# A layer norm's mean square by a full matrix behind the next q projection, and masks laid by two half-height products

## The diff under test

The one-column matrix of 1/128 becomes a full matrix of 128 x 128. Its product with the squares leaves the mean square on all partitions; it stands behind the q projection of the next iteration, where the spreading transpose stood. The logarithm and exponential act on 128 columns, behind the copy of the projected q and before the load of the Gelu table. The copy of the centred tile is gone: VectorE reads it from PSUM and the factor from SBUF. The mask pattern is held twice on the rows: for all tiles but the first of a layer one product reads rows 0 to 63, the other rows 64 to 127.

```diff
@@ constants @@
+    pattern = np.zeros((P, 2, 2 * W))
+    for r in (0, 2 * W):
+        pattern[r:r + W] = np.concatenate([before, now], 1)[:, None]
+        pattern[r + W:r + 2 * W] = np.concatenate([now, before], 1)[:, None]
+    pattern[2 * W:3 * W, 0] = np.concatenate([now, np.full((W, W), NEG)], 1)
...
+        select[2 * W + row, 1, m] = 1
...
-        "c_ident": f(np.eye(P)), "c_mean": f(np.full((P, 1), 1.0 / C)),
+        "c_ident": f(np.eye(P)), "c_mean": f(np.full((P, P), 1.0 / C)),
@@ scalar @@
                     copied(0, q_proj, q_sin, q_sq, q_copied)
                 if on(n, 3):
 
+                    act.wait_ge(var_ready, n - 2)
+                    act.activation(logv[:, :], bank[:, 6, 3 * P:4 * P], ACT.Ln, bias=eps[:, 0:1]).then_inc(logv_ready, 1)
+                    act.wait_ge(logv_ready, n - 2)
+                    wait(act, xg_ready, n - 3)
+                    act.activation(rstd[:, :], logv[:, :], ACT.Exp, scale=-0.5).then_inc(rstd_ready, 1)
                     act.activation(fetch[:, 0:1], eps[:, 0:1], ACT.Gelu)
...
                     act.wait_ge(xc_ready, n - 1)
-                    wait(act, xg_ready, n - 2)
-                    act.activation(xc[:, :], bank[:, 6, 0:P], ACT.Copy).then_inc(xc_read, 1)
                     wait(act, var_ready, n - 2)
                     act.activation(xsq[:, :], bank[:, 6, 0:P], ACT.Square).then_inc(xsq_ready, 1)
...
-                if on(n, 2):
-
-                    act.wait_ge(var_ready, n - 1)
-                    act.activation(logv[:, :], bank[:, 6, 3 * P:3 * P + 1], ACT.Ln, bias=eps[:, 0:1]).then_inc(logv_ready, 1)
-                    act.wait_ge(logv_ready, n - 1)
-                    wait(act, rb_ready, n - 2)
-                    act.activation(rstd[:, :], logv[:, :], ACT.Exp, scale=-0.5).then_inc(rstd_ready, 1)
@@ tensor @@
-                    pe.wait_ge(rstd_ready, n - 2)
-                    pe.transpose(bank[:, 6, 0:P], rstd.to_broadcast([P, P]), ident[:, :]).then_inc(rb_ready, 1)
+                    pe.wait_ge(xsq_ready, n - 2)
+                    mm(bank[:, 6, 3 * P:4 * P], mean[:, :], xsq[:, :], start=True, stop=True).then_inc(var_ready, 1)
...
                     for odd in range(2):
-                        mm(bank[:, 4 + odd, :], select[:, 1 if ts else 0, :], pattern8[:, :, :], start=True, stop=True)
+                        r = slice(DH * odd, DH * odd + DH) if ts else slice(0, P)
+                        mm(bank[:, 4 + odd, :], select[r, 1 if ts else 0, :], pattern8[r, 1 if ts else 0], start=True, stop=True)
...
-                if on(n, 2):
-                    pe.wait_ge(xsq_ready, n - 1)
-                    pe.wait_ge(xc_read, n - 1)
                 if on(n, 0) and turned_back(t):
 
                     pe.wait_ge(kT_read, 2 * n)
+                    wait(pe, xsq_ready, n - 1)
                     mm(bank[:, 6, P:P + 8 * W], back[:, :], kT[:, 1 - t % 2, :, P:P + W], start=True, stop=True).then_inc(back_ready, 1)
-                if on(n, 2):
-                    mm(bank[:, 6, 3 * P:3 * P + 1], xsq[:, :], mean[:, :], start=True, stop=True).then_inc(var_ready, 1)
@@ vector @@
-                    ve.wait_ge(rb_ready, n - 2)
-                    ve.wait_ge(xc_read, n - 2)
+                    ve.wait_ge(rstd_ready, n - 2)
                     wait(ve, ln_ready, n - 3)
-                    ve.scalar_tensor_tensor(out=xcg[:, :], in0=bank[:, 6, 0:P], scalar=ln_g[:, bass.ds(at(t, l, 3)[1], 1)], in1=xc[:, :],
+                    ve.scalar_tensor_tensor(out=xcg[:, :], in0=bank[:, 6, 0:P], scalar=ln_g[:, bass.ds(at(t, l, 3)[1], 1)], in1=rstd[:, :],
                                             op0=ALU.mult, op1=ALU.mult).then_inc(xg_ready, 1)
```

More of the change, by code:

```diff
@@ L241, in build @@
         centre = sb("centre", [P, P])
-        mean = sb("mean", [P, 1])
+        mean = sb("mean", [P, P])
         one = sb("one", [P, 1])
-        pattern = sb("pattern", [P, 2 * W], BF16)
-        pattern8 = sb("pattern8", [P, 8, 2 * W], BF16)
+        logv = sb("logv", [P, P])
+        rstd = sb("rstd", [P, P])
+        pattern = sb("pattern", [P, 2, 2 * W], BF16)
+        pattern8 = sb("pattern8", [P, 2, 8, 2 * W], BF16)
         select = sb("select", [P, 2, P], BF16)
@@ L302, in build @@
         hT = part(3, P)
-        xc = part(P)
         used[0] = 8192
@@ L321, in build @@
         smax, ssum, rsum = part(H), part(H), part(H)
-        logv, rstd = part(1), part(1)
         xsq, xcg, xn2 = (part(P) for _ in range(3))
@@ L400, in build @@
         qk_ready = sem("qk_ready")
-        rb_ready = sem("rb_ready")
         resid_ready = sem("resid_ready")
@@ L440, in build @@
         x_norm = sem("x_norm")
-        xc_read = sem("xc_read")
         xc_ready = sem("xc_ready")
@@ L654, in _ @@
             for dst, n in ((rot[:, :, :], "rot"), (back[:, :], "back"), (centre[:, :], "centre"), (mean[:, :], "mean"),
-                           (pattern[:, :], "pattern"), (select[:, :, :], "select"),
+                           (pattern[:, :, :], "pattern"), (select[:, :, :], "select"),
                            (trik, "tri_k"), (triq, "tri_q")):
@@ L1022, in _ @@
             pe.wait_ge(tiles_clear, 2)
-            pe.wait_ge(pattern_ready, 1)
+            pe.wait_ge(pattern_ready, 2)
             def it(n, t, l):
@@ L1083, in it @@
                     wait(pe, v_passed, 32 * (n - 2))
-                    mm(bank[:, 4, 0:1], ident[:, :], mean[:, :], start=True, stop=True)
+                    mm(bank[:, 4, 0:1], ident[:, :], mean[:, 0:1], start=True, stop=True)
                     for i in range(8):
@@ L1234, in _ @@
             ve.wait_ge(const_in, 16 * NCONST)
-            ve.tensor_copy(pattern8[:, :, :], pattern[:, :].unsqueeze(1).to_broadcast([P, 8, 2 * W])).then_inc(pattern_ready, 1)
+            for i in range(2):
+                ve.tensor_copy(pattern8[:, i], pattern[:, i:i + 1, :].to_broadcast([P, 8, 2 * W])).then_inc(pattern_ready, 1)
             for b in range(4):
```

## The program it belongs to

```python
def ffn_layer(x, g, bln, W1, b1, W2, b2):
    mu = x.mean(-1, keepdims=True)
    var = ((x - mu) ** 2).mean(-1, keepdims=True)
    xn = (x - mu) / jnp.sqrt(var + 1e-05) * g + bln
    hg = xn @ W1 + b1
    a, gate = jnp.split(hg, 2, -1)
    return a * jax.nn.gelu(gate, approximate=False) @ W2 + b2

# local attention: 16 heads of 64, windows of 32 keys, each looking one window back
mask = (it < jb) | (it > jb + w) | (jb == -1)
sim = jnp.einsum('bhwie,bhwje->bhwij', bq, bk2) * QK_SCALE
sim = jnp.where(mask, -jnp.finfo(sim.dtype).max, sim)

for i in range(6):
    x = attn_layer(shift_tokens(x), Wqkv[i], q_scale[i], k_scale[i], Wo[i]) + x
    x = ffn_layer(shift_tokens(x), ln_g[i], ln_b[i], W1[i], b1[i], W2[i], b2[i]) + x
```

## The kernel as it stood

| what | value |
|---|---|
| time, median of 3 | 2464.79 us (2464.75 to 2466.71) |
| the profiled execution's own time | 2465.46 us |
| its span | 2463.5 us |
| busy: PE, DVE, ACT, POOL | 2239.0, 2055.1, 1697.7, 976.6 us |
| from 700 to 2400 us, busy: PE, DVE, ACT, POOL | 1639.31, 1506.17, 1301.32, 863.71 us of 1700 |
| granted TensorE clock from 700 to 2400 us | 1.00 of full speed |

### One profiled run, no edit

One profiled execution on the slowest core, in us unless ns is written; L12 is line 12 of the kernel. 1 busy time (PEld: TensorE's weight loads), 2 busy tenths in 40 slices (PEclk: granted clock), 3 DMA queues, 4 the chain that ended last, 5 costly groups with the idle time before them and its releaser, 6 DMA issues. The chain is left out here.

```text
span 2463.5 us, 85734 instructions
## 1 busy us (share of the span) xinstructions
PE 2239.0 (91%) x36660; PEld 1443.7 (59%) x36660; DVE 2055.1 (83%) x2724; ACT 1697.7 (69%) x3578; POOL 976.6 (40%) x562
## 2 busy tenths in 40 slices
PE   3699999997699999999999999999999999999994
PEld 2233333332367667677667677777677666677663
DVE  7588777766688888888888898988888888888984
ACT  1245667675477777777777777777777777787773
POOL 2500101000454554554455554554554555455440
PEclk8699999998799999999999999999999999999996
DMA  4500303010011112111211112111121111211110
GB/s 118 60 1 8 36 4 39 2 39 6 18 33 33 29 49 58 28 33 32 54 50 32 28 32 61 45 33 31 30 66 39 30 31 41 60 35 33 28 32 22
DMA packets 69752, 88.75 MB, mean 36 GB/s; under 512 B 23118, under 2 KB 38556, under 8 KB 69356
## 3 DMA queue, kind: packets, MB, share of 16 engines
q1 hardware_dynamic: 63238, 73.44, 12.0%
q0 software_dynamic: 5056, 8.65, 2.7%
q10 hardware_dynamic: 1080, 1.18, 0.4%
HBM read 28.48 MB, written 4.39 MB: 13 GB/s over the span
## 5 line engine op out<-in xcount | busy, mean ns | idle before, releaser
L702 POOL TENSOR_TENSOR arena<-arena 128x1024 f32<-128x1024 f32 x192 | 495.3, 2580 | 228.4 <-ACT arena L784 228.4
L756 ACT ACTIVATE arena<-bank 128x512 f32<-128x512 f32 (+3 forms) x640 | 317.8, 551 | 219.0 <-PE bank L953 126.0
L809 ACT ACTIVATE arena<-bank 128x512 f32<-128x512 f32 x768 | 419.0, 602 | 43.0 <-PE bank L1037 42.8
L1037 PEld LDWEIGHTS bank<-ident,arena 128*128 128x128 f32 x3072 | 338.7, 142 | 178.0 <-issue 113.9
L719 POOL TENSOR_TENSOR arena<-arena 128x1024 f32<-128x1024 f32 x96 | 182.4, 1900 | 628.6 <-ACT arena L784 628.6
L1037 PE MATMUL bank<-ident,arena 128*128 128x128 f32 x3072 | 416.7, 278 | 12.7 <-DVE arena L1398 8.4
L1264 DVE TENSOR_REDUCE arena<-bank 128x1 f32<-128x1024 f32 (+7 forms) x384 | 335.6, 908 | 96.4 <-PE bank L934 54.1
L784 ACT ACTIVATE arena<-bank 128x1024 f32<-128x1024 f32 x192 | 194.9, 1015 | 283.9 <-PE bank L1031 283.9
L1031 PE MATMUL bank<-wqk,arena 128*128 128x512 f32 x768 | 381.8, 620 | 4.9 <-issue 2.7
L1385 DVE TENSOR_REDUCE arena<-arena 128x16 f32<-128x1024 f32 x192 | 233.3, 1215 | 125.5 <-POOL arena L708 120.7
L1378 DVE TENSOR_TENSOR arena<-bank,arena 128x1024 f32<-128x1024 f32 x192 | 234.2, 1220 | 9.1 <-ACT arena L784 6.1
(11 more groups left out here) (157 smaller groups left out, 3529.5 us busy)
## 6 DMA issues: line engine op xcount, KB each, us to landing
arena<-arena SPq DMA_DIRECT2D x768, 64.0 KB, 2.0
arena<-qk_parts POOLq DMA_DIRECT2D x54, 128.0 KB, 9.2
wqk<-in_L_ffn_Wqkv SPq DMA_DIRECT2D x12, 512.0 KB, 3.8
qk_parts<-arena SPq DMA_DIRECT2D x24, 128.0 KB, 3.1
wv<-in_L_ffn_Wqkv SPq DMA_DIRECT2D x6, 512.0 KB, 4.1
wo<-in_L_ffn_Wo SPq DMA_DIRECT2D x6, 512.0 KB, 3.9
w<-in_L_ffn_W SPq DMA_DIRECT2D x6, 341.0 KB, 3.3
out<-x SPq DMA_DIRECT2D x1, 1024.0 KB, 5.1
```

Source lines behind the costliest of these rows:

```text
L702: gp.tensor_tensor(rots[:, s], raw_qk[:, s], tab(l, t, s, 1).to_broadcast([P, H, DH]), ALU.mult).then_inc(done, 1)
L756: act.activation(ring[:, u % 8, lo:QC], bank[:, 4 + u % 3, lo:QC], ACT.Exp, scale=SCALE1).then_inc(exp_done, 1)
L809: act.activation(dst, bank[:, src + b, :].rearrange("p (k t) -> p k t", k=4), ACT.Copy).then_inc(done, 1)
L1037: last = pe.transpose(bank[:, out + b, P * (i % 4):P * (i % 4) + P], src[:, i].rearrange("p h d -> p (h d)"), ident[:, :])
```

## Forecast, written ahead of the run

The prediction took the local stage as bound by both a nearly always busy TensorE and an almost gapless ring through the other engines. From 0.56 us at most and about 0.5 us it counted 0.35 us times 96, 34 us: 2431 us, range 2408 to 2458.

## Measured

New time over old: 0.9887, so faster.

The changed kernel takes 2437.00 us (median of 4 runs, 2434.93 to 2439.30) against 2465.66 us (4 runs): 28.66 us less. The ratio on record is 0.9887 with a 95% interval of 0.9873 to 0.9901 (the two medians alone give 0.9884). That is inside the predicted range, 6 us above the point.

What follows compares the result with a forecast made beforehand.

Steps and rivals of the forecast that it cites:

- The masks are worth some 0.3 us: Local stage, TensorE: two mask products, 0.59 us one after the other, should overlap on half the rows each, saving some 0.3 us.
- TensorE's share of the sum: Local stage: TensorE gives back 0.54 - 0.28 + 0.30 = 0.56 us at most per iteration.
- The ring gets about 0.5 us shorter: Local stage, ScalarE, GpSimd, VectorE and back: logarithm, exponential and centred tile's copy leave ScalarE's stretch, saving about 0.5 us.
- 0.35 us, times 96: Local stage, 96 tiles: TensorE and ring must both shorten, other waits take some; 0.35 us each, 34 us in all.
- two gains: Local stage, per iteration: TensorE gives back 0.56 us at most, the ring about 0.5 us.
- The counter-case: 128-column logarithm and exponential delay the Gelu table load; 0.3 us reaching TensorE per iteration gives 2494 us; slower: chance 0.08.

## Review

### Why the time came out right and the reason did not

**The main cause.** The gain is made in the iterations, about every fourth one, in which TensorE stands still among the values' products of the local attention until its next block of instructions has come in. (An iteration is counted from one softmax exponential to the next; the usual one takes 18.0 us.) In the kernel before, 25 of 90 iterations had such a stall of 1.38 us on average, the output projection then came a microsecond after VectorE was ready for it, and the iteration took 19.31 us. The change took two waits for ScalarE out of TensorE's stream ahead of these products: the wait for the copy of the centred tile, and that of the spreading transpose for the exponential. After it, such an iteration takes 18.24 us; together they exceed 18.0 us by 6.4 us instead of 32.8 us. Other iterations give back some of this, and over 90 iterations the excess falls from 42.5 to 21.2 us. That is 21.3 of the 28.7 us by which the profiled spans differ (2463.5 and 2434.8 us); the rest lies outside the 90 iterations and was not followed. That these waits matter is shown by a kernel with the change's new order on ScalarE and VectorE, its half-height masks and its full product, but with both waits back on idle work, the mean square's product back in front of the q projection, and ScalarE's old stretch refilled by idle work: 1.0032 of before (1.0019 to 1.0045), 29 stalls. Without the wait for the copy it was 0.9912, with 12 stalls, and without either wait 0.9884, with 5. The waits do not act by holding TensorE up: the values' products start 4.91, 4.90 and 4.89 us after the exponential in these three kernels. They act on the transfer of the instruction block that opens late in the products (in their last 96 instructions): at the median it begins 0.1 us after the products with both waits, and 2.9 us ahead of them without the wait for the copy.

**"The masks are worth some 0.3 us" was wrong in its size and in its place on the path.** The two mask products do overlap, but take 0.39 us for 0.59 us, which saves 0.20 us; and the full product of the mean square, put at 0.28 us from four products in a row, took 0.38 us. By these figures TensorE's share of the sum, put at 0.56 us, would have been 0.36 us. But neither counts where it stands: with the masks' part alone the kernel took 0.9997 of before, and with the mean square's part alone 0.9879. The masks come after the output projection in TensorE's order; in the usual iteration TensorE ends the scores 1.05 us before VectorE takes their maxima (14.46 and 15.51 us after the exponential), so what is won there is waited away.

**"The ring gets about 0.5 us shorter" was wrong.** The ring runs from ScalarE's copy of the projected q over GpSimd's rotation and square to VectorE. In the usual iteration the copy does start 0.47 us earlier, 4.46 us after the exponential instead of 4.93. GpSimd's rotation then starts earlier and takes longer, 3.22 instead of 2.80 us, and its square ends at 10.62 instead of 10.66 us. The usual iteration is 18.01 instead of 18.02 us. With ScalarE's old stretch refilled by idle work and the product back in front of the projection, the copy started at 4.89 us, the rotation took 2.80 us, and the usual iteration was 17.99 us. That a unit would finish earlier by what it starts earlier was the step that failed.

**"0.35 us, times 96" came near the total by luck.** The forecast of 2431 us was 6 us off, but from two gains that were not made in the usual iteration. The mean over 90 iterations fell from 18.47 to 18.23 us, 0.24 us each, but no ordinary iteration became shorter. The prediction took one iteration for all of them. The long ones before the change, one of which lay at 1528 to 1540 us in the trace of before with its 1.39 us "issue", and the 31 such waits of the values' products, 36.7 us in total, were not in the sum.

**The counter-case did not happen.** It had logarithm and exponential, now 128 columns wide, delay the load of the Gelu table and with it TensorE. Logarithm and exponential take 0.36 and 0.31 us in front of the load of the Gelu table, and the multiplication that needs them waited 2.4 us in all from 700 to 2400 us, in two iterations. There was room for them behind the copy of q.

**What stays open.** Why a wait ahead of the products makes the transfer of the next block begin later is not settled. The waiting transpose alone gave 12 stalled iterations, both waits gave 29; the wait for the copy alone was not tried, and neither wait was put back with the product behind the projection, as the change has it. In the changed kernel the stalls remain (27, of 1.06 us on average) and in the stalled iterations the products start earlier, 4.23 instead of 4.94 us after the exponential; with the product put back in front of the projection, the stalls nearly vanish (2) at an equal or better time, 0.9865. Nor is it explained why ScalarE's refilled stretch costs 0.5 per cent with the product behind the projection (0.9939 against 0.9887) and 0.2 per cent with the product in front (0.9887 against 0.9865); in the first of these most iterations take 18.4 us instead of 18.0.

### What to carry to other kernels

Take the iterations of a pipelined loop one by one before summing a change over them: a mean hides that most are unchanged and every fourth carries the loss. When an engine with thousands of small instructions stands still for a reason that the profile calls "issue", look at what its stream waits for a few microseconds earlier, and try moving or dropping waits for other engines there, even such as seem to hold nothing up: here a standalone one that cost the products 0.01 us in their start cost the kernel over 1 per cent. A stage won behind the point where the next engine needs the result, or handed to an engine that slows down when it runs beside another, is worth nothing until that point itself moves.

### What the runs showed of the hardware

TensorE's instructions come in blocks of 256, and every stall of over 0.4 us among the values' and the score products sits on the edge of one. Counting TensorE's records in order, a weight load and its product as two and a standalone wait as one, all 625 gaps of over 0.4 us between weight loads within the values' and the score products, in the eleven kernels from 640 to 2370 us, fall on an instruction whose number leaves 193 or 194 when divided by 256. The page of before shows the same size (queue and kind: packets, MB, share of 16 engines), 4.75 MB in 290 packets, 16.4 KB each:

```profile
q8 instruction: 290, 4.75, 0.8%
```

The Trainium skill, page "Advanced Engine Details and Errata", section "ISA Cache", states cache lines of 16 KB, 256 instructions; the positions of the gaps and the size of the packets agree.

The stalls go with late transfers of these packets. With transfers and edges paired in order, each of the 625 gaps ended 1.12 to 1.63 us after its transfer had ended, while at the 1433 other edges among these products the transfer had ended 5.5 us ahead in the median. For an edge in the last 96 instructions of the values' products the transfer began, in the median, 0.04 us after the products' start before the change, 0.4 us ahead of it in the changed kernel, 2.9 us ahead with the product in front and the waiting transpose, and 0.1 us after it with the wait for the copy added; of such edges 32 of 37, 27 of 33, 13 of 38 and 31 of 36 stalled.

The place of the edge matters too. The values' products are 256 instructions in about 1.5 us; an edge in their first 160 never cost more than 0.05 us, on average over any 32 instructions and in any of the five kernels below. For an edge in the last 96, by thirds, the mean gap was:

| edge after instruction | before | after | product in front, ScalarE refilled | the same with a waiting transpose | and with the wait for the copy |
|---|---|---|---|---|---|
| 160 to 191 | 0.57 us | 0.68 us | 0.01 us | 0.01 us | 0.86 us |
| 192 to 223 | 1.56 us | 1.25 us | 0.03 us | 0.01 us | 1.57 us |
| 224 to 255 | 1.61 us | 1.17 us | 0.56 us | 1.17 us | 1.62 us |

Edges fall on all parts of the products equally often in all of them (8 to 16 per 32 instructions), so it is not that a kernel had its edges elsewhere: an edge in the same place costs 1.57 us or 0.01 us with one wait more or less ahead of it.

GpSimd's rotation, a product of two tiles in SBUF, took between 2.35 and 3.47 us in the changed kernel, for the same shape. Where VectorE's own product of two SBUF tiles (line 1391) did not run beside it, it took 2.37 us on average (92 of 183); where it ran beside it for over 1 us, 3.36 us (71). The Trainium skill, page "Advanced Engine Details and Errata", section "GPSIMD Details", says that the Pool engine shares a read and a write interface with VectorE and conflicts with its instructions of two SBUF inputs. The trace agrees: started 0.46 us earlier in the usual iteration, the rotation of q ran beside more of VectorE's product and took 0.42 us longer.
